# Causal mask written by ScalarE in 45 of 64 attention groups, with four pieces of a turn placed elsewhere

**Profile.** How to read it: one execution, slowest core, us unless ns; L and a number is a source line. 1 busy time by engine, 2 the same in 40 slices (tenths; PEclk the granted TensorE clock), 3 DMA queues, 4 the chain that set the end, 5 groups by cost and what they waited for, 6 DMA issues and landing times.

```text
span 1442.7 us, 25090 instructions
## 1 busy us (share of the span) xinstructions
PE 1266.5 (88%) x8800; PEld 1031.7 (72%) x8800; DVE 1023.2 (71%) x2808; ACT 707.9 (49%) x2091; POOL 423.7 (29%) x461
## 2 busy tenths in 40 slices
PE   0777799999999999999999699999999849999990
PEld 0665577777777777777777477777777648888780
DVE  8886687888777788787877778888888624444340
ACT  1995365655565666565665642222222105555450
POOL 2995411101011111101111001444445523433343
PEclk9999899999999999999999899999999979999995
DMA  4355455444555543334434432753221148989952
GB/s 157 74 111 110 110 158 166 117 136 133 155 173 173 158 117 100 96 98 132 132 103 117 152 102 92 265 188 99 93 67 62 31 120 271 298 283 294 279 151 36
DMA packets 122157, 206.14 MB, mean 143 GB/s; under 512 B 26529, under 2 KB 62881, under 8 KB 121136
## 3 DMA queue, kind: packets, MB, share of 16 engines
q1 hardware_dynamic: 96384, 167.13, 37.8%
q0 software_dynamic: 25264, 36.89, 9.9%
q10 hardware_dynamic: 384, 0.52, 0.1%
HBM read 106.00 MB, written 85.20 MB: 133 GB/s over the span
## 4 chain that ended last, share of the span: by engine, by line
PE 61%; DVE 14%; ACT 11%; DMA 6%; issue 5%; POOL 1%; SPq 0%; ACTq 0%; POOLq 0%; DVEq 0%
PE pj L773 16%; PE pj L784 6%; DMA out_h<-yr,dest 6%; PE py L1151 5%; PE pg L1043 5%; PE pu L1043 5%; PE peg L1529 3%; PE pta L844 3%; PE peu L1529 3%; ACT scaled L157 3%; ACT turned L158 3%; DVE p L677 2%; DVE tl L617 2%; PE ptb L844 2%; PE pey L1541 2%
## 5 line engine op out<-in xcount | busy, mean ns | idle before, releaser
L773 PE MATMUL pj<-wh_qkv,xh 128*128 128x512 f32 x384 | 161.5, 421 | 15.6 <-DVE tl L617 11.0
L513 POOL DMA_DIRECT2D stack<-tl x120 | 59.4, 501 | 347.0 <-DVE tl L617 343.8
L773 PE MATMUL pj<-wh_qkv,xl 128*128 128x512 f32 x384 | 152.8, 398 | 0.0
L773 PE MATMUL pj<-wl_qkv,xh 128*128 128x512 f32 x384 | 151.9, 396 | 0.0
L1018 POOL DMA_INDIRECT slot_rows<-xn,slots x128 | 127.2, 994 | 53.9 <-issue 39.6
L677 DVE TENSOR_SCALAR p<-p,rden 128x128 f32<-128x128 f32 (+1 forms) x512 | 135.5, 318 | 6.8
L537 ACT ACTIVATE p<-s,nbias 128x128 f32<-128x128 f32 x256 | 90.3, 368 | 91.0 <-DVE nbias L667 91.0
L339 PE MATMUL psk<-q,cw 64*64 64x128 f32 x1024 | 66.0, 280 | 61.1 <-DVE q L289 59.0
L1609 DVE COPY xTe<-px 128x512 f32<-128x512 f32 x32 | 22.1, 691 | 129.8 <-PE px L1518 129.8
L339 PEld LDWEIGHTS psk<-q,cw 64*64 64x64 f32 x1024 | 59.2, 137 | 67.7 <-POOLq L321 46.2
L773 PEld LDWEIGHTS pj<-wh_qkv,xh 128*128 128x128 f32 x384 | 73.5, 191 | 39.1 <-DVE tl L617 15.6
(11 more groups left out here) (231 smaller groups left out, 3547.1 us busy)
## 6 DMA issues: line engine op xcount, KB each, us to landing
stack<-th SPq DMA_DIRECT2D x240, 128.0 KB, 3.8
wg<-in_gate SPq DMA_DIRECT2D x32, 512.0 KB, 4.4
wu<-in_up SPq DMA_DIRECT2D x32, 512.0 KB, 5.4
wd<-in_down SPq DMA_DIRECT2D x32, 512.0 KB, 6.4
stack<-tl POOLq DMA_DIRECT2D x120, 128.0 KB, 3.7
slot_rows<-bare SPq DMA_DIRECT2D x8, 1440.0 KB, 7.0
xg<-slot_rows SPq DMA_DIRECT2D x32, 288.0 KB
hres<-h_dram SPq DMA_DIRECT2D x16, 512.0 KB, 4.8
```

The lines of the kernel that those rows point to most:

```text
L513: g.dma_start(stack[t.other][part * DH:(part + 1) * DH, k, h].bitcast(F32), tl[h * DH:(h + 1) * DH, k].bitcast(F32)).then_inc(low_stacked, 16)
L773: last = mm(dst, a, b, start=(m == 0), stop=(m == len(parts) - 1))
```

**Timings so far.**

| stretch | what it is | length us | TensorE busy | VectorE busy | ScalarE busy |
|---|---|---|---|---|---|
| whole span | all stages | 1442.7 | 1266.5 | 1023.2 | 707.9 |
| 500 to 820 us | attention turns | 320.0 | 300.71 | 254.66 | 191.25 |
| 594.0 to 602.0 | group 1 of one turn | 8.0 | 8.00 | 7.37 | 4.11 |
| 602.0 to 610.7 | group 2 | 8.7 | 7.68 | 8.30 | 6.39 |
| 610.7 to 622.0 | group 3 | 11.3 | 11.02 | 8.10 | 7.90 |

**Computes.**

```python
h = tok(x, ...)                                   # (16, 256, 512)
q, k, v = rope(ln(h) @ wq.T), rope(ln(h) @ wk.T), ln(h) @ wv.T   # 16 heads of 32
attn = einsum('bqhd,bkhd->bhqk', q, k) * scale
attn = where(tril(ones(S, S)), attn, -inf)        # the causal mask
probs = softmax(attn)
h = h + einsum('bhqk,bkhd->bqhd', probs, v).reshape(B, S, D) @ wo.T
h = h + moe(ln(h), ...)
```

**Change tried.** In 45 of the 64 groups (groups 0 to 2 of a turn, without the very first group and without groups 1 and 2 of the last turn) the mask matmuls are gone. ScalarE writes the mask with a copy into the three banks, one group ahead, after the exponentials of that bank have read it; the score matmuls add to what it wrote. In the other 19 groups the mask is still written by matmuls, now 256 columns at a time. The mask tensor holds a zero block and a triangular block, so that the write to s1a or s1b covers all 512 columns.

Four pieces move. The first residual add of a turn goes from before the row maxima of group 0 to after the first division there. In groups 2 and 3 the first turned pair goes ahead of the scores on TensorE, and its low part ahead of the first row maxima on VectorE. The output product of group 1 goes from after the scores of group 2 to after the first transposed probabilities of group 2, with its eviction on ScalarE after that group's first one, and that group's first eviction now waits for the product to be done.

```diff
@@ -393,6 +393,12 @@
             if not self.outputs:
                 return n % 2, 5 + max(n // 2, 1)
             return n % 2, self.b * 7 + (5 + n // 2)
+
+        def masked(self, g):
+
+            if self.last and g or g == NG - 1 or g + self.b == 0:
+                return None
+            return 3 * (self.b * (NG - 1) + g)
 
         def rotated(self, name):
 
@@ -537,6 +543,12 @@
                 last = A(dst, src, ACT.Exp, bias=nbias[:, u, h:h + 1], accum_out=den[:, u, h:h + 1])
             last.then_inc(exp_done, 1)
 
+        def set_mask(G, part):
+            act.wait_ge(exp_done, G * 3 + part + 1)
+            dst, src = (s1[part - 1], maskb[:].rearrange("p a b c -> p a (b c)")) if part else (
+                s0, maskb[:, 0:1, 1, :].to_broadcast([P, GH, P]))
+            A(dst[:], src, ACT.Copy).then_inc(mask_set, 1)
+
         def split_out(G, g):
             act.wait_ge(od_full, G + 1)
             A(oh[:, g], od[:], ACT.Copy).then_inc(oh_ready, 1)
@@ -555,7 +567,7 @@
                     if g >= 2 and part < 2 and t.projects:
                         copy(act, t, "qk"[g - 2] + "T" + "ab"[part], th[:, g - 2, 2 * part:2 * part + 2], th_ready)
                     exps(G(g), part)
-                if g:
+                if g in (1, 3):
                     split_out(G(g - 1), g - 1)
                 for k, dst in enumerate((pt0[:, :, 0:P], pt1[:])):
                     if g == 3 and t.projects:
@@ -563,12 +575,21 @@
                     if k:
                         act.wait_ge(ptb_full, G(g) + 1)
                         A(pt0[:, :, P:S], ptb[:], ACT.Copy).then_inc(ptb_free, 1)
+                    if g == 2 and k == 0:
+                        act.wait_ge(od_full, G(2))
                     act.wait_ge(pta_full, G(g) * 2 + k + 1)
                     A(dst, pta[:], ACT.Copy).then_inc(pta_free, 1)
+                    after = turns[t.b + (g == 3)] if t.b + (g == 3) < NB else None
+                    if g == 2 and k == 0:
+                        split_out(G(1), 1)
+                    if k == 0 and after and after.masked((g + 1) % NG) is not None:
+                        for part in range(3):
+                            set_mask(G(g), part)
                 if t.last:
                     ffn.act_head(act, g)
 
         t = FIRST
+        act.wait_ge(loaded, 64)
         copy(act, t, "v0", vv[:, t.other, 0], None)
         copy(act, t, "xT1", xh[:, 1], xh_ready)
         for part in range(2):
@@ -696,14 +717,14 @@
                         split_out(G(-1), NG - 1)
                     if t.projects:
                         lower_x(dve, t, 1)
-                    if t.outputs:
-                        add(t.b - 1, 0, t.pj("O0")[1])
-                greatest(G(g), 0)
                 if g >= 2 and t.projects:
                     lower_qk(t, "qk"[g - 2] + "Ta")
+                greatest(G(g), 0)
                 greatest(G(g), 1)
                 greatest(G(g), 2)
                 divide(G(g), [0])
+                if g == 0 and t.outputs:
+                    add(t.b - 1, 0, t.pj("O0")[1])
                 if g >= 2 and t.projects:
                     lower_qk(t, "qk"[g - 2] + "Tb")
                 divide(G(g), [1, 2])
@@ -819,11 +840,14 @@
             for part, hs in enumerate(HEADS):
                 u, dst = (1, s1[part - 1]) if part else (0, s0)
 
-                if G:
-                    pe.wait_ge(exp_done, G * 3 - 2 + part)
-
-                mm(dst[:, :, P:S] if u else dst[:], identb[:], maskb[:, 0:len(hs), :], start=True, stop=False,
-                   skip_group_check=True)
+                if t.masked(g) is not None:
+                    pe.wait_ge(mask_set, t.masked(g) - 2 + part)
+                else:
+                    if G:
+                        pe.wait_ge(exp_done, G * 3 - 2 + part)
+                    for n in range(0, len(hs), 2):
+                        mm(dst[:, n:n + 2, P:S] if u else dst[:, n:n + 2], identb[:], maskb[:, :, 1, :], start=(n == 0),
+                           stop=False, skip_group_check=True)
                 for n, h in enumerate(hs):
                     last = mm(dst[:, n, :], q_[0:3 * DH, h, g, u * P:(u + 1) * P], k_[0:3 * DH, h, g, 0:(u + 1) * P],
                               start=False, stop=True, skip_group_check=True)
@@ -871,11 +895,12 @@
                 free_bank(pe, t, "O0")
                 out_proj(t.b - 1, 0)
             for g in range(NG):
+                if g >= 2 and t.projects:
+                    turn_qk(t, "qk"[g - 2] + "Ta")
                 scores(t, g)
                 if g >= 2 and t.projects:
-                    turn_qk(t, "qk"[g - 2] + "Ta")
                     turn_qk(t, "qk"[g - 2] + "Tb")
-                if g:
+                if g in (1, 3):
                     weigh(G(g - 1), g - 1, t.mine)
                 if g == 0 and t.outputs:
                     free_bank(pe, t, "O1")
@@ -887,6 +912,8 @@
                             project(t, name)
                     if t.last:
                         ffn.pe_head(pe, g, k)
+                    if g == 2 and k:
+                        weigh(G(1), 1, t.mine)
                     turn_p(t, g, parts)
 
         t = FIRST
@@ -1644,7 +1671,7 @@
         sem = lambda name: ctx.enter_context(nc.semaphore(name))
         ident = ctx.enter_context(nc.sbuf_tensor("ident", [P, P], F32))
         identb = ctx.enter_context(nc.sbuf_tensor("identb", [P, P], BF16))
-        maskb = ctx.enter_context(nc.sbuf_tensor("maskb", [P, GH, P], BF16))
+        maskb = ctx.enter_context(nc.sbuf_tensor("maskb", [P, 2, 2, P], BF16))
         rope = ctx.enter_context(nc.sbuf_tensor("rope", [P, 2, 2, 2, DH], F32))
 
         stage_o, wo, wd_split = share(
@@ -1797,7 +1824,7 @@
     ident = np.eye(P, dtype=np.float32)
     p = np.arange(P)
     mask = np.where(p[None, :] <= p[:, None], 0.0, -1e30).astype(bf)
-    mask = np.broadcast_to(mask[:, None, :], (P, GH, P))
+    mask = np.broadcast_to(np.stack([np.zeros_like(mask), mask], 1)[:, None], (P, 2, 2, P))
     tri = (p[:, None] < p[None, :]).astype(bf)
     e = np.arange(NE, dtype=np.float32)
     iota = np.broadcast_to(np.stack([e - NE, e - NGRP, e * CAP]), (P, 3, NE))
```

More of the change, by code:

```diff
@@ L362, in attention @@
     od_full, oh_ready, ol_ready = sem("od_full"), sem("oh_ready"), sem("ol_ready")
-    hres_loaded = sem("hres_loaded")
+    hres_loaded, mask_set = sem("hres_loaded"), sem("mask_set")
     x_loaded, low_stacked = sem("x1_loaded"), sem("low_stacked")
```

**Estimate beforehand.** VectorE was taken to bound groups 0 to 2 and TensorE alone the rest of the turn; a net +0.9 us a turn over 14 turns, +12.6 us, gave 1452 us, range 1430 to 1462.

**Effect.** The kernel now needs 3.1% more time.

The changed kernel takes 1483.38 us (median of 4 runs, 1478.65 to 1491.33) against 1439.44 us: a ratio of 1.0307, interval 1.0285 to 1.033. It is slower by 44 us, about three and a half times the 12.6 us of the forecast. The profiled execution took 1481.53 us, with a span of 1479.7 us against 1442.7 us and a mean granted clock of 0.958 against 0.969. So the two traces explain 37.0 us; the profiled execution of the kernel before, 1444.48 us, lay 5 us above its median.

What follows compares the result with a forecast made beforehand.

Steps and rivals of the forecast that it cites:

- sum of 0.9 us a turn: Per turn, group 3's later v0 projection with the late VectorE start counted in: +0.9 us, over 14 turns +12.6 us.
- the clock: TensorE's granted clock behind idle stretches: the prediction had no term for it.
- VectorE bounds groups 0 to 2, so the removed mask matmuls are worth little: Groups 0 to 2: VectorE busy 23.3 of 24.9 us, so 22 us of removed matmuls mostly become TensorE idle time.
- The case against the forecast: Whole turn: TensorE is the real bound, 22 us come out nearly whole, 1420 us; faster by over 0.2% got 0.25.
- ScalarE has room for the writes: ScalarE takes three mask writes, about 0.5 us each, and mostly has room: it waited 2.11 us before the v1 copy.
- The moved residual add lets VectorE start group 0 later, +0.4 us: Group 0: VectorE starts on the scores at about 585.3 instead of on the add at 584.90, +0.4 us.
- The earlier split of group 2's turned pair returns 0.26 us: The turned pair's earlier split gives back 0.26 us of the loss from VectorE's later start.
- Moving the output product gains nothing on this path: Group 2: the moved product fills a TensorE wait of 0.73 us that VectorE sets, gaining nothing.
- Group 3's pair waits for the rotation, and the v0 projection starts later: Group 3: pair needs the rotation ending near 612.1, TensorE free at 610.94; projection near 615.3 instead of 614.38.

**Why the prediction was right in direction and far too small in size.**

The main cause of the slower time is the turned pair that was put ahead of the scores in group 3. With that one piece put back, the changed kernel takes 1452.2 us instead of 1483.38 us, and done alone on the kernel before it makes 1472.63 us out of 1441.21 us. TensorE then waits 1.81 us in each turn for a rotation on VectorE, where before it did the scores. That costs 1.02 us a turn, and in six of the 13 full turns the granted clock falls to the lower level behind the idle stretch (a dip), for another 1.5 us in five of them and 2.9 us in the first.

The forecast was 1452 us, and 1462 us at most. Two steps of it failed above all: its sum of 0.9 us a turn, where a turn without a dip grew by 1.88 us, and the clock, which it put at nothing and which added 0.8 us a turn on average. Step by step:

- *VectorE bounds groups 0 to 2, so the removed mask matmuls are worth little.* Right. The masks alone, 22 us of TensorE work, brought 0.33 us a turn, and the kernel with them alone took 1433.67 us against 1441.21 us. With the whole change VectorE took 24.91 us from its start of group 0 to the end of group 2's divisions, and before 24.88 us. The case against the forecast, that TensorE is the bound throughout and the masks come out nearly whole at 1420 us, failed by the same 1433.67 us.
- *ScalarE has room for the writes.* Right. They take 0.6 to 0.7 us each, about 0.52 us from start to start, and the run with the masks alone is faster, not slower. The room did shrink: the wait of 2.11 us ahead of the v1 copy is 0.21 us in a turn without a dip.
- *The moved residual add lets VectorE start group 0 later, +0.4 us.* Right in mechanism. From the start of the output projection to VectorE's start of the group it was 612.98 - 609.48 = 3.50 us, and before 584.90 - 581.73 = 3.17 us. Putting the add back returned 0.22 us a turn, about half of the 0.4 us.
- *The earlier split of group 2's turned pair returns 0.26 us.* This failed. The wait of 0.26 us did go, but already with the masks. The row maxima now stand behind the pair's low part, so the exponentials start later and VectorE waits 0.38 us for them. Group 2's pair ahead of the scores costs 0.46 us a turn, measured as masks with and without it.
- *Moving the output product gains nothing on this path.* It gained nothing, but it wasn't free: it costs 0.50 us a turn, which the sum put at nothing. ScalarE's copy of the product comes so late that VectorE waits 0.40 us ahead of the k1 rotation, which is just what group 3's pair waits for. The forecast had looked at TensorE's gap only, and not at who reads the product.
- *Group 3's pair waits for the rotation, and the v0 projection starts later.* The mechanism was right and the terms too small. The sum had the projection 2.32 + 3.03 = 5.35 us behind the end of group 2's divisions, 0.75 us later than the 4.60 us before; it stood 6.09 us behind them. The rotation ended 640.70 - 637.89 = 2.81 us after the divisions instead of 612.10 - 609.78 = 2.32 us, mostly by the 0.40 us above. The pair started 0.14 us after the rotation's end, where the sum had nothing. From the pair to the projection it took 643.98 - 640.84 = 3.14 us, where the sum had 3.03 us.
- *The sum.* 12.6 us were forecast for 14 turns, 0.9 us each: 0.4 - 0.26 = 0.14 us for VectorE's start and the 0.75 us. A turn without a dip grew by 43.61 - 41.73 = 1.88 us: VectorE's later start of 0.33 us, 24.91 - 24.88 = 0.03 us, and 6.09 - 4.60 = 1.49 us make nearly all of it.
- *What was left out: the clock.* The forecast priced the idle stretch as time that passes once. Over the 13 full turns the dips add 10.6 us. With 14 matmuls of no use put into the wait, every turn took 43.6 us and the kernel 1469.7 us instead of 1483.38 us. Two levels appear in the rows: 1.00 and about 0.5 of the granted clock, that is 2.4 and 1.2 GHz.

The Trainium skill, page "TensorE: Matmul & The Clock Gate", section "Part 1: The HAM clock gate", gives the array a clock of 2.4 GHz when it is busy and one of 1.2 GHz that it falls back to after idleness. The trace agrees in the levels and in the order: 0.51 granted over 597.1 to 600.4 us, behind waits of 0.63 us and 1.80 us. But the same waits stood in the next turn without a fall. The Trainium skill, page "PSUM — Partial Sum Buffer", section "Engine vs sequencer instructions", says that ScalarE and VectorE take their instructions strictly first in, first out. The trace agrees: the k1 rotation on VectorE stands behind the low part of the output product, which waits 0.40 us for ScalarE, though the rotation doesn't need it.

What stays open: why the dip comes in every second turn of the changed kernel, and in seven turns in a row and one later turn in the kernel with the pair moved alone, though the waits are the same in all turns. Of the 44 us between the medians the traces compared here show 37.0 us, and about 2 of these lie outside the full turns; neither rest was followed up.

**What to carry to other kernels.**

Find out which engine sets the pace of a stretch before pricing work taken off another: 22 us off TensorE were worth 0.33 us a turn because VectorE was busy almost without a break. Try each piece of such a change alone: the masks by themselves made the kernel 7.5 us faster (1433.67 against 1441.21 us), and the moved pieces lost it again. Where engines take their instructions in order, before an instruction is put ahead of others, compare when its input is ready with when the engine is free; independent work such as the scores belongs in front of the wait. An idle stretch on TensorE costs twice when the clock falls behind it, as it did in six of 13 turns here, so look at the granted clock of the stretch after each new wait, and compare the turns one by one, because an average hides an alternation.

**What the hardware showed unexpectedly.**

The clock fell behind short waits of TensorE, and not each time. With group 3's pair moved alone, waits of 0.74 us and 1.31 us stood one behind the other in every turn, and 8 of 13 turns had a dip. With the whole change they were 0.63 us and 1.81 us, and six of 13 had one; with the second shortened to 0.27 us by filler none had. But a single wait of 1.42 us in every turn, in the kernel with the masks on ScalarE and group 2's pair moved, brought no dip either, so the length of one wait doesn't tell (that kernel ran on another chip than the one with the pair alone). In the kernel with group 3's scores put back, waits of 0.63 us and 0.46 us left the turns at 42.58 us.

A turn with a dip was 1.5 to 1.6 us longer (one was 2.9 us longer), with the clock at the lower level for 3.3 us in the stretch shown. The pair moved alone cost 1.03 us in a turn without a dip and 2.0 us on average: (742.39 - 173.88) / 13 = 43.73 us against 41.73 us.
